# Feed-forward stage of a fused layer: one operand of VectorE's two-operand steps moved to PSUM, and the rows turned later

## The chip, the cores and the metric

The kernel runs on one core of a Trainium2 chip. The metric is device time of one execution in microseconds. Three runs of the kernel before gave 2776.95, 2766.67 and 2776.22 us, a median of 2776.22 us.

## The reference

The program is a long fused network on 4096 tokens of 256 features, all in float32: an attention block, a gated recurrence, a mixture of experts, then a block in hyperbolic space (Poincare ball), a linear-attention block, a GRU and a second mixture of experts. The stage that is changed is the second half of the hyperbolic block, `_L1_cond_ref`:

```python
def mobius_add(x, y):
    x2, y2, xy = sum(x*x), sum(y*y), sum(x*y)
    num = (1 + 2 * xy + y2) * x + (1 - x2) * y
    return num / (1 + 2 * xy + x2 * y2).clip(EPS)

attn_t = g_msa * logmap0(attn_out)
x = mobius_add(residual, expmap0(attn_t))
residual = x
xn = layer_norm(logmap0(x))
xm = expmap0(xn * (1 + sc_mlp) + sh_mlp)
ff = plin(plin(xm, w_f1, b_f1), w_f2, b_f2)   # plin(x) = expmap0(logmap0(x) @ w + b)
ff_t = g_mlp * logmap0(ff)
return mobius_add(residual, expmap0(ff_t))
```

`w_f1` is 256x1024 and `w_f2` 1024x256. All the maps reduce to a factor per token, worked out from norms and dot products. The last `mobius_add` above is done by the next stage of the kernel.

## The kernel before

The program is eight stages, one after another, each a block in which every engine has its own instruction list and waits on semaphores. The stage here is `stage_mlp`. It works on 4096 tokens as 8 groups of 512 (`GROUPS`; a group is 4 tiles of 128 tokens). Everything lives in SBUF, except that the gate rows come by DMA from DRAM, two groups ahead, issued by SyncE when the group two earlier has been gated.

For each group the work is this. VectorE finishes the attention output (`first`: a factor per token from a norm, then four 128x256 steps that scale and add the bias row `b_o`). GpSimd multiplies by the gate (`gated`) and then with the residual (`dot`, into `prod`). ScalarE takes squared lengths of both (`zlengths`, `vlengths`). VectorE sums the product per token (`products`), and works out the factors of the hyperbolic addition in class `MobiusChain`: `dve_lengths` and `dve_factors` are 6 and 22 steps on arrays of 128x4 elements, each waiting for the one before, with three looks at ScalarE for logarithms and exponentials (`act_second`, `act_length`). ScalarE scales the residual into `prod` (`residual`), VectorE adds and takes mean and variance (`add`), `NormChain` turns those into the factors of the layer norm (13 more small steps, three looks at ScalarE), and `normed` writes the normalised rows `xn`. TensorE turns the rows (`turn`, 8 transposes into banks 0 and 1), VectorE applies scale and shift (`modulated`: from PSUM to `uT` with a multiply, then `uT` in place with an add), ScalarE squares (`square`), TensorE sums over the features with a matrix of ones (`norms`, bank 2), VectorE bounds it (`bounded`), ScalarE takes a power (`factor`), VectorE scales (`scaled`, giving `uTs`). Then TensorE runs the two matrix products: 8 blocks `f1` into banks 4 to 7, which ScalarE moves to `f1T` and GpSimd squares and sums (`square(t, m)`, 15 steps, into `sqf`), and the second product `f2` into the same banks; at last a small product (`fn`, bank 3) gives the squared length of `f1T` for each token, and VectorE copies it out (`fnk`).

The stage is pipelined by hand. A prologue does groups 0 and 1; then round t (0 to 7) runs the products of group t, and for n = t+1 the turning, modulation and scaling, for a = t+2 the hyperbolic addition and the norm, for f = t+3 the step `first`. The order inside a round is written out for each engine:

- TensorE: f1 block 0, turn(n), blocks 1 to 7, norms(n), f2, fn. Turn waits for `xn` of group n, which VectorE wrote at the end of the round before.
- VectorE: modulated(n), products(a), lengths and factors(a), bounded(n), scaled(n), add(a) with the norm chain, normed(a), first(f), and the copy of fn(t).
- GpSimd: gated(a), dot(a), then the 15 squaring steps. `prod` is one buffer, so dot(a) waits until the addition of the group before has read it.

Lines: L1999 is the turning, L2005 norms, L2019 f1, L2028 f2, L2034 fn; on VectorE L1131 to L1165 are `MobiusChain`, L1068 to L1084 `NormChain`, L2144 first, L2148 products, L2158 to L2164 add, L2173 normed, L2179 and L2180 modulated, L2184 bounded, L2191 scaled, L2226 fnk; on ScalarE L2042 lengths, L2057 residual, L2061 square, L2070 the move of f1, L2074 that of f2; on GpSimd L1961 gated, L1969 dot, L1975 to L1979 the squaring.

## Time and profile before

| what | value |
|---|---|
| median of three runs | 2776.22 us |
| the profiled execution, its own time | 2771.3 us |
| its span in the trace | 2769.5 us |
| TensorE busy, share of the span | 2330.3 us, 84% |
| VectorE | 1482.5 us, 54% |
| ScalarE | 1014.7 us, 37% |
| GpSimd | 976.9 us, 35% |
| the stage, first instruction to last (from the timeline) | 1306.0 to 1660.4 us |
| its eight rounds, first f1 block to the last fn | 1348.8 to 1660.3 us |

Busy time of TensorE counts matmuls whose ends are modelled. The clock column of a window is the TensorE clock that was granted, as a share of 2.4 GHz; 0.50 is 1.2 GHz. In the timeline "idle before" is the idle time of the engine just before the row, with the instruction that ended it. A row of the timeline can hold several instructions of a kind (x8). The shares of busy time are averages over eight stages with different limits, so the stage has to be read by itself.

### The profile page before, as it was taken

Reading aid. Unit: us, or ns where it says so; the run is one execution under the profiler, and the core shown is the slowest. Engines: PE = TensorE matmul, PEld = TensorE weight load, DVE = VectorE, ACT = ScalarE, POOL = GpSimd, SP = SyncE. Lnnn points to the kernel's source line nnn. Section 1 sums busy time; section 2 is a strip of 40 time slices with the busy share of each in tenths; the row PEclk is TensorE's granted clock in tenths of the full one; section 3 lists DMA queues with packets and bytes.
Section 4 is the critical chain, followed back from the end, with each engine's and each line's share of the span. In section 5 each row is a group of like instructions: output and inputs, shape, how many; then the busy total and the mean of one; then the engine's idle time right before and its main releaser. Section 6 shows DMA issues by size and latency. Waiting matters only on the chain. (4 is left out here: it accounts for less than half of the span.)

```text
span 2769.5 us, 36762 instructions
## 1 busy us (share of the span) xinstructions
PE 2330.3 (84%) x12022; PEld 1562.5 (56%) x12022; DVE 1482.5 (54%) x3550; ACT 1014.7 (37%) x2417; POOL 976.9 (35%) x928
## 2 busy tenths in 40 slices
PE   5888888998994699996488983999998998996997
PEld 2545444333683366664255651556566777784876
DVE  3445457876336588886788816565631222232325
ACT  2222223443121265665343423454533333332330
POOL 3243343332457455553355651212110000018144
PEclk9999999999997799998699996999999999988998
DMA  6200000001298100001000001000001000003454
GB/s 216 86 0 0 0 0 1 0 0 63 88 293 248 30 1 0 0 0 46 20 16 8 16 0 30 19 24 23 9 35 69 0 0 0 0 20 129 141 172 148
DMA packets 85591, 135.13 MB, mean 49 GB/s; under 512 B 9186, under 2 KB 71011, under 8 KB 84323
## 3 DMA queue, kind: packets, MB, share of 16 engines
q1 hardware_dynamic: 73186, 100.12, 11.0%
q0 software_dynamic: 12288, 33.57, 3.9%
q8 instruction: 60, 0.98, 0.1%
q14 instruction: 57, 0.46, 0.1%
HBM read 76.90 MB, written 56.75 MB: 48 GB/s over the span
## 5 line engine op out<-in xcount | busy, mean ns | idle before, releaser
L349 POOL TENSOR_TENSOR sb<-sb 128x512 f32<-128x512 f32 x128 | 129.4, 1043 | 257.1 <-ACT sb L603 188.1
L2708 PEld LDWEIGHTS ps<-sb 128*128 128x128 f32 x1536 | 186.4, 191 | 54.6 <-DVE sb L2766 43.4
L2708 PE MATMUL ps<-sb 128*128 128x64 f32 x1536 | 191.8, 275 | 25.9 <-DVE sb L2766 24.1
L2680 POOL COPY sb<-sb 128x512 f32 x16 | 9.8, 612 | 362.6 <-DVE sb L2766 362.6
L1649 POOL TENSOR_TENSOR sb<-sb 128x512 f32<-128x512 f32 x128 | 129.5, 1046 | 4.1 <-ACT sb L1772 4.1
L2019 PE MATMUL ps<-sb 128*128 128x512 f32 x256 | 124.3, 643 | 3.5 <-DVE sb L2191 3.5
L2692 PE MATMUL ps<-sb 128*128 (+1 forms) x408 | 121.5, 404 | 2.4 <-PEq L2663 2.4
L2411 PE MATMUL ps<-sb 128*128 128x256 f32 x512 | 113.6, 381 | 6.2 <-ACT sb L2456 6.2
L2406 PE MATMUL ps<-sb 128*128 128x512 f32 x256 | 115.3, 605 | 3.5 <-ACT sb L2451 1.9
L2028 PE MATMUL ps<-sb 128*128 128x256 f32 x512 | 111.9, 379 | 0.8 <-ACT sb L2070 0.8
L2411 PEld LDWEIGHTS ps<-sb 128*128 128x128 f32 x512 | 96.2, 190 | 25.4 <-ACT sb L2456 12.8
L2307 POOL TENSOR_TENSOR sb<-sb 128x1024 f32<-128x1024 f32 x8 | 18.8, 2349 | 258.0 <-ACT sb L2428 258.0
L2028 PEld LDWEIGHTS ps<-sb 128*128 128x128 f32 x512 | 97.2, 190 | 17.8 <-issue 3.3
L2880 POOL DMA_INDIRECT sb<-ys,words x64 | 62.9, 983 | 123.0 <-DMA ys<-sb 57.0
L3104 DVE TENSOR_TENSOR sb<-sb 128x512 f32<-128x512 f32 x40 | 32.0, 801 | 123.2 <-ACT sb L3044 123.2
L2758 DVE TENSOR_TENSOR sb<-sb 128x128 f32<-128x128 f32 x64 | 18.7, 292 | 147.9 <-ACT sb L2741 147.9
L357 PE MATMUL ps<-sb 128*64 128x512 f32 x256 | 68.6, 660 | 31.1 <-POOL sb L349 22.7
L1727 PE MATMUL ps<-sb 128*128 128x512 f32 (+1 forms) x256 | 92.5, 506 | 0.0
L772 PE MATMUL ps<-sb 128*128 128x512 f32 x192 | 84.4, 596 | 6.2 <-DVE sb L917 5.3
L1276 POOL DMA_INDIRECT xs<-sb,words x64 | 62.1, 970 | 78.1 <-DVE words L1459 58.9
L2019 PEld LDWEIGHTS ps<-sb 128*128 128x128 f32 x256 | 52.3, 210 | 65.6 <-issue 60.5
L2406 PEld LDWEIGHTS ps<-sb 128*128 128x128 f32 x256 | 48.1, 192 | 65.5 <-issue 55.5
(428 smaller groups left out, 5713.5 us busy)
## 6 DMA issues: line engine op xcount, KB each, us to landing
sb<-xs SPq DMA_DIRECT2D x80, 256.0 KB, 3.7
ys<-sb SPq DMA_DIRECT2D x80, 256.0 KB, 2.6
xs<-sb SPq DMA_DIRECT2D x20, 512.0 KB, 15.0
sb<-gates SPq DMA_DIRECT2D x32, 256.0 KB, 4.8
sb<-w_exp SPq DMA_DIRECT2D x1, 4616.0 KB, 13.9
sb<-x SPq DMA_DIRECT2D x8, 512.0 KB, 3.8
xr<-sb SPq DMA_DIRECT2D x32, 128.0 KB, 2.9
sb<-xr SPq DMA_DIRECT2D x8, 512.0 KB, 4.3
```

The lines of the kernel that those rows point to most:

```text
L349: ins = pool.tensor_tensor(self.kb[:, m, b, :, :], bc(keys(m, b), 1, HH), bc(const(self.core, "head"), 2, NS), ALU.mult)
L357: ins = pe.matmul(self.core.bank(self.score_banks[m])[NS * b:NS * b + NS, :], queries(m, b), self.kb[:, m, b, :, :], start=True, stop=True)
L772: ins = pe.matmul(core.bank(2 * n + m), (Wf, Wi, Wh)[n][:, k, m * P:(m + 1) * P], X[:, k, t * GT:(t + 1) * GT], start=(k == 0), stop=(k == ...
L1649: ins = pool.tensor_tensor(kb[(i - 3) % 2][:, m, b, :, :], bc(qkT[(i - 3) % 2][:, 2 + m, b * NS:(b + 1) * NS], 1, HH), bc(const(core, "hea ...
L1727: ins = pe.matmul(core.bank(bank)[:, 0:hi - lo], uT[(i - 1) % 2][:, k, :], Wqkv[:, k, lo:hi], start=(k == 0), stop=(k == KD - 1))
L2019: ins = pe.matmul(core.bank(4 + m % 4), Wf1[:, k, m * P:(m + 1) * P], uTs[:, k, :], start=(k == 0), stop=(k == KD - 1))
L2028: ins = pe.matmul(core.bank(4 + j)[:, 0:D], f1T[:, m, j * P:(j + 1) * P], Wf2[:, m, :], start=(m == 0), stop=(m == KF - 1))
L2406: ins = pe.matmul(core.bank(4 + m % 4), W1[:, k, m * P:(m + 1) * P], uT1[:, k, :], start=(k == 0), stop=(k == KD - 1))
L2411: ins = pe.matmul(core.bank(4 + j)[:, 0:D], gT[:, m, j * P:(j + 1) * P], W2[:, m, :], start=(m == 0), stop=(m == KF - 1))
L2692: yield lambda n=n, m=m, k=k, dst=dst: pe.matmul(dst, W[n][:, k, m * P:(m + 1) * P], x(k), start=(m == 0 and k == 0), stop=False, skip_gro ...
L2708: ins = pe.matmul(gate(i, n)[:, m, :], W[n][:, KD + k, m * P:(m + 1) * P], x[:, k, :], start=False, stop=(k == KD - 1), skip_group_check=True)
L2880: pool.indirect_dma_start(pair[:, n, c, :], None, ys[v][:, :], bass.IndirectOffsetOnAxis(ap=posu[v][:, c * WTILES + n:c * WTILES + n + 1], ...
```

## The change

Four things are changed in `stage_mlp`, one of them through the class `MobiusChain`, which the next stage uses as well.

- PSUM operands. The bias row `b_o` is copied once into PSUM bank 3 (256 columns of it). `MobiusChain` gets six 128x4 arrays in the same bank (kk, den, tmp and copies of nv and sz, and q), so that each of its steps with two tensor operands has one in PSUM; a step that copies nv is added and the square of nv is kept from before its root as q; the fourth power step is written as two products. `modulated` multiplies in place in PSUM and the add reads from there. fn moves from bank 3 to bank 2, which it shares with norms, with waits for that.
- The rows are turned after f1 block 3 in place of block 0.
- GpSimd's products are made ahead: `prod` is two buffers, gated and dot run three groups ahead, and after the squaring steps of a round.
- The orders of VectorE and ScalarE in a round are written anew: on VectorE products(a), lengths(a), first(f) now stand ahead of modulated(n), and add(a) ahead of bounded(n) and scaled(n); the norm chain comes after those.

In the next stage (`stage_linear`) `MobiusChain` has no bank, and its arrays stay in SBUF; its count of steps goes from 25 to 26.

```diff
-    LINKS, FROM_DVE, FROM_ACT = 25, 2, 5
+    LINKS, FROM_DVE, FROM_ACT = 26, 2, 5
+    APART, CELLS = 1, 6
...
+        self.nvp, self.szp, self.q = self.nv, self.sz, h.work[9][:, sl]
+        if self.apart:
+            cell = lambda i: core.bank(bank)[:, TILES * i:TILES * (i + 1)]
+            self.kk, self.den, self.tmp, self.nvp, self.szp, self.q = (cell(i) for i in range(self.CELLS))
...
-        L(dve.tensor_scalar(self.sz, self.sz, 1.0, None, ALU.min))
-        L(dve.tensor_tensor(self.nv, self.vn2, self.sz, ALU.mult))
-        L(dve.tensor_tensor(self.nv, self.nv, self.sz, ALU.mult))
+        L(dve.tensor_scalar(self.szp, self.sz, 1.0, None, ALU.min))
+        L(dve.tensor_tensor(self.nv, self.vn2, self.szp, ALU.mult))
+        L(dve.tensor_tensor(self.nv, self.nv, self.szp, ALU.mult))
+        L(dve.tensor_scalar(self.q, self.nv, TINY, None, ALU.max))
...
+        if self.apart:
+            L(dve.tensor_copy(self.nvp, nv))
+        L(dve.scalar_tensor_tensor(tmp, e, 1.0, self.nvp, ALU.add, ALU.mult))
         L(dve.reciprocal(tmp, tmp))
         L(dve.scalar_tensor_tensor(kk, e, 1.0, tmp, ALU.subtract, ALU.mult))
-        L(dve.tensor_tensor(tmp, nv, nv, ALU.mult))
-        L(dve.tensor_scalar(e, tmp, -17.0 / 315, 2.0 / 15, ALU.mult, ALU.add))
+        L(dve.tensor_scalar(e, q, -17.0 / 315, 2.0 / 15, ALU.mult, ALU.add))
...
-        L(dve.tensor_tensor(self.kn, kk, nv, ALU.mult))
-        L(dve.tensor_tensor(self.kn, self.kn, self.kn, ALU.mult))
+        L(dve.tensor_tensor(kn, kk, nv, ALU.mult))
+        L(dve.tensor_tensor(den, kk, kn, ALU.mult))
+        L(dve.tensor_tensor(tmp, den, nv, ALU.mult))
...
-        b_o = core.at(HROWS + 3 * D, D)
+        b_o, b_row = core.bank(3)[:, 2 * P:2 * P + D], core.at(HROWS + 3 * D, D)
-        prod = core.at(WA + 7 * K1, TILES, D)
+        prod = [core.at(off, TILES, D) for off in (WA + 7 * K1, R2 + 6 * K1)]
-        mob = [MobiusChain(core, g, h, t) for t in range(GROUPS)]
+        mob = [MobiusChain(core, g, h, t, 3) for t in range(GROUPS)]
...
-                gated(0)
-                dot(0)
-                gated(1)
-                dot(1)
+                for a in range(3):
+                    gated(a)
+                    dot(a)
                 for t in range(GROUPS):
-                    a = some(t + 2)
-                    if a is not None:
-                        gated(a)
-                        dot(a)
                     for m in range(KF):
                         square(t, m)
+                    if t + 3 < GROUPS:
+                        gated(t + 3)
+                        dot(t + 3)
...
                 def turn(n):
                     pe.wait_ge(*g["xn"].done(n, TILES))
+                    if n:
+                        pe.wait_ge(*g["us"].done(n - 1, KD))
...
                 def norms(n):
                     pe.wait_ge(*g["usq"].done(n, 1))
+                    if n >= 2:
+                        pe.wait_ge(*g["fnk"].done(n - 2, 1))
...
-                        if m == 0 and n is not None:
+                        if m == 3 and n is not None:
                             turn(n)
...
                     pe.wait_ge(*g["f1q"].done(t, 1))
-                    if t:
+                    if n is not None:
+                        pe.wait_ge(*g["sb1"].done(n, 1))
+                    else:
                         pe.wait_ge(*g["fnk"].done(t - 1, 1))
...
-                        ins = pe.matmul(core.bank(3)[:, j:j + 1], sqf[0][:, j * P:(j + 1) * P], ones[:, 0:1], start=True, stop=True)
+                        ins = pe.matmul(core.bank(2)[:, j:j + 1], sqf[0][:, j * P:(j + 1) * P], ones[:, 0:1], start=True, stop=True)
...
-                        g["um"](dve, dve.tensor_tensor(u, core.bank(k, GB, NS), bc(adaT[:, 2 * SC_MLP + k, n * GB:(n + 1) * GB], 2, NS), ALU.mult), n)
-                        g["us"].mark(dve.tensor_tensor(u, u, bc(adaT[:, 2 * SH_MLP + k, n * GB:(n + 1) * GB], 2, NS), ALU.add), n)
+                        x = core.bank(k, GB, NS)
+                        g["um"](dve, dve.tensor_tensor(x, x, bc(adaT[:, 2 * SC_MLP + k, n * GB:(n + 1) * GB], 2, NS), ALU.mult), n)
+                        g["us"].mark(dve.tensor_tensor(u, x, bc(adaT[:, 2 * SH_MLP + k, n * GB:(n + 1) * GB], 2, NS), ALU.add), n)
```

The other steps of `dve_factors` keep their form, with `tmp`, `den`, `kk`, `q`, `nvp` and `szp` in PSUM. The order of VectorE's prologue and rounds:

```diff
+                g["row"](dve, dve.tensor_copy(b_o, b_row), 0)
                 first(0)
                 first(1)
                 products(0)
                 middle(0)
                 mob[0].dve_factors(dve, "weighed")
-                products(1)
                 add(0)
+                nrm[0].dve(dve, "nlink")
                 normed(0)
                 modulated(0)
+                products(1)
+                middle(1)
                 bounded(0)
                 scaled(0)
-                middle(1)
                 mob[1].dve_factors(dve, "weighed")
                 add(1)
+                nrm[1].dve(dve, "nlink")
                 normed(1)
                 first(2)
                 for t in range(GROUPS):
                     n, a, f = some(t + 1), some(t + 2), some(t + 3)
-                    if n is not None:
-                        modulated(n)
                     if a is not None:
                         products(a)
                         middle(a)
+                    if f is not None:
+                        first(f)
+                    if n is not None:
+                        modulated(n)
+                    if a is not None:
                         mob[a].dve_factors(dve, "weighed")
+                        add(a)
                     if n is not None:
                         bounded(n)
                         scaled(n)
                     if a is not None:
-                        add(a)
+                        nrm[a].dve(dve, "nlink")
                         normed(a)
-                    if f is not None:
-                        first(f)
                     dve.wait_ge(*g["fn"].done(t, 1))
```

ScalarE's round was f1(0), f1(1), vlengths(a), f1(2), f1(3), square(n), f1(4), act_second(a), f1(5), act_length(a), f1(6), f1(7), factor(n), f2(0), residual(a), f2(1), norm looks(a), f2(2), norm look(a), first(f), f2(3), zlengths(f). It becomes f1(0), vlengths(a), f1(1), act_second(a), f1(2), act_length(a), f1(3), first(f), f1(4), zlengths(f), f1(5), square(n), f1(6), f1(7), residual(a), factor(n), f2(0), f2(1), norm looks(a), f2(2), norm look(a), f2(3). In its prologue factor(0) moves behind act_second(1) and act_length(1).

## Rows read from the trace of the kernel before

**Rows 1.** Windows: prologue piece and one round; us busy and instructions, PEclk, DMA.

```profile
1340.00:1360.00 20.00, 7.57 (x8) 2.35 (x8) 10.66 (x49) 5.53 (x14) 0.00 (x0) 0.50 0.00 0
1473.60:1513.60 40.00, 34.07 (x119) 22.26 (x118) 33.16 (x75) 17.67 (x48) 22.68 (x17) 0.91 0.05 14
```

**Rows 2.** Timeline of TensorE in the stage: start us, us, line, count, idle before.

```profile
1348.83 3.78 PE L2019 MATMUL ps<-sb 128*128 128x512 f32 x4 [3.52 <-DVE sb L2191]
1364.46 1.97 PE L1999 MATMUL ps<-sb 128*128 128x128 f32 x8 [11.84 <-DVE sb L2173]
...
1395.31 1.96 PE L2019 MATMUL ps<-sb 128*128 128x512 f32 x4
...
1473.62 1.96 PE L2019 MATMUL ps<-sb 128*128 128x512 f32 x4
1481.52 1.97 PE L1999 MATMUL ps<-sb 128*128 128x128 f32 x8 [5.93 <-DVE sb L2173]
1483.28 14.11 PE L2019 MATMUL ps<-sb 128*128 128x512 f32 x28
1497.23 1.88 PE L2005 MATMUL ps<-sb 128*128 128x512 f32 x4
1498.94 13.98 PE L2028 MATMUL ps<-sb 128*128 128x256 f32 x64
...
1513.57 1.96 PE L2019 MATMUL ps<-sb 128*128 128x512 f32 x4
...
1630.63 13.98 PE L2019 MATMUL ps<-sb 128*128 128x512 f32 x32
```

**Rows 3.** Waits from round 0 on: who waited for whom, us, times, longest.

```profile
PE ps L1999 <- DVE sb L2173: 34.1, 6, 6.1
```

**Rows 4.** Groups by shape, whole stage: busy us, mean ns of one, idle before.

```profile
L1975 POOL TENSOR_TENSOR sb<-sb 128x512 f32<-128x512 f32 x64 | 69.9, 1092 | 33.2 <-ACT sb L2070 28.9
...
L2070 ACT ACTIVATE sb<-ps,sb 128x512 f32<-128x512 f32 x64 | 44.0, 687 | 32.4 <-PE ps L2019 30.9
L2180 DVE TENSOR_TENSOR sb<-sb 128x512 f32<-128x512 f32 x16 | 29.2, 1827 | 0.6
L2042 ACT ACTIVATE sb<-sb 128x256 f32<-128x256 f32 x49 | 20.4, 416 | 3.7 <-DVE sb L2144 2.5
...
L1969 POOL TENSOR_TENSOR sb<-sb 128x1024 f32<-128x1024 f32 x6 | 16.1, 2684 | 0.5
...
L2179 DVE TENSOR_TENSOR sb<-ps,sb 128x512 f32<-128x512 f32 x16 | 10.9, 682 | 2.3 <-PE ps L1999 2.3
...
L2061 ACT ACTIVATE sb<-sb 128x1024 f32<-128x1024 f32 x8 | 8.4, 1048 | 5.7 <-DVE sb L2180 5.7
...
L1148 DVE TENSOR_SCALAR sb<-sb 128x4 f32<-128x4 f32 x7 | 6.2, 892 | 0.2
...
L1072 DVE COPY sb<-sb 128x4 f32<-128x4 f32 x8 | 1.3, 163 | 0.0
...
L2226 DVE COPY sb<-ps 128x4 f32<-128x4 f32 x8 | 1.2, 155 | 39.4 <-PE ps L2034 39.4
```

**Rows 5.** Timeline of the factor chain while GpSimd is idle (prologue, group 1).

```profile
1351.10 0.16 DVE L1144 SCALAR_TENSOR_TENSOR sb<-sb 128x4 f32<-128x4 f32 x1 [0.81 <-ACT sb L1119]
...
1354.69 0.16 DVE L1162 TENSOR_TENSOR sb<-sb 128x4 f32<-128x4 f32 x1
```

**Rows 6.** Timeline of the same engine in round 2, GpSimd working.

```profile
1456.78 0.16 DVE L1144 SCALAR_TENSOR_TENSOR sb<-sb 128x4 f32<-128x4 f32 x1
...
1466.90 0.86 DVE L1162 TENSOR_TENSOR sb<-sb 128x4 f32<-128x4 f32 x1
...
1472.69 1.66 DVE L2158 SCALAR_TENSOR_TENSOR sb<-sb 128x256 f32<-128x256 f32 x4
...
1475.99 0.16 DVE L1068 TENSOR_TENSOR sb<-sb 128x4 f32<-128x4 f32 x1
...
1480.08 1.38 DVE L2173 TENSOR_SCALAR sb<-sb 128x256 f32<-128x256 f32 x4
```

More of the change, by code:

```diff
@@ L1964, in dot @@
                     pool.wait_ge(*g["vg"].done(a, 1))
-                    if a >= 2:
-                        pool.wait_ge(*g["added"].done(a - 1, TILES))
-                    elif a:
-                        pool.wait_ge(*g["xvr"].done(0, 1))
-                    g["xvp"].mark(pool.tensor_tensor(prod, v[a % 2], group(XR, a), ALU.mult), a)
+                    g["xvp"].mark(pool.tensor_tensor(prod[a % 2], v[a % 2], group(XR, a), ALU.mult), a)
                 def square(t, m):
@@ L2091, in _ @@
                 square(0)
-                factor(0)
                 mob[1].act_second(act)
                 mob[1].act_length(act)
+                factor(0)
                 residual(1)
@@ L2122, in _ @@
                     f2(t, 0)
-                    if a is not None:
-                        residual(a)
                     f2(t, 1)
@@ L2147, in products @@
                     dve.wait_ge(*g["xvp"].done(a, 1))
-                    g["xvr"](dve, dve.tensor_reduce(mob[a].xv, prod, AX.X, ALU.add), a)
+                    g["xvr"](dve, dve.tensor_reduce(mob[a].xv, prod[a % 2], AX.X, ALU.add), a)
                 def middle(a):
@@ L2210, in _ @@
                     n, a, f = some(t + 1), some(t + 2), some(t + 3)
+                    if a is not None:
+                        products(a)
+                        middle(a)
+                    if f is not None:
+                        first(f)
                     if n is not None:
@@ L2213, in _ @@
                     if a is not None:
-                        products(a)
-                        middle(a)
                         mob[a].dve_factors(dve, "weighed")
+                        add(a)
                     if n is not None:
@@ L2220, in _ @@
                     if a is not None:
-                        add(a)
+                        nrm[a].dve(dve, "nlink")
                         normed(a)
-                    if f is not None:
-                        first(f)
                     dve.wait_ge(*g["fn"].done(t, 1))
-                    g["fnk"].mark(dve.tensor_copy(h.tn2[:, t * TILES:(t + 1) * TILES], core.bank(3)[:, 0:TILES]), t)
+                    g["fnk"].mark(dve.tensor_copy(h.tn2[:, t * TILES:(t + 1) * TILES], core.bank(2)[:, 0:TILES]), t)
 X4T = R2
```

49 lines of the change are left out of this document (24 added, 25 removed).

## The prediction

> **What bounds the kernel now.** The page of the profile gives TensorE as the busiest engine, but its shares run over eight stages, so I went to the stage itself. First the timeline of TensorE: round 3 begins at 1473.62 with f1 block 0 and round 4 at 1513.57, so a round takes 39.95 us. In it TensorE works without a gap except in one place: after block 0 it sits idle for 5.93 us until the rows of the next group are normalised, then turns them [rows 2]. The waits say that this is the rule: six such waits, 34.1 us together, and no other wait of TensorE of that size in the rounds [rows 3]. In round 0 the same wait is 11.84 us [rows 2]. So every round ends on VectorE's list: fn(t-1) ends, VectorE still has its norm chain and `normed` to do, and the transposes wait for them.
>
> Why VectorE is late is in the groups by shape and in its timeline. It is busy 33.16 of the 40.00 us of a round, GpSimd 22.68 [rows 1]. A step on 128x4 elements takes 0.16 us where only one operand can meet GpSimd or GpSimd is idle, but the mean of L1148 is 0.89 us, and the add of `modulated` (L2180, both operands in SBUF) takes 1.83 us where its neighbour of the same size with one operand in PSUM (L2179) takes 0.68 [rows 4]. The same chain L1144 to L1162 takes 3.59 us in the prologue, GpSimd idle [rows 5], and 10.12 us in round 2 [rows 6]. GpSimd's steps are 1.09 us (L1975) and 2.68 us (L1969) long [rows 4], and VectorE's waits have just such lengths. So VectorE waits for GpSimd's current instruction on about every second step.
>
> The idle time has a second price. Four matmuls of f1 take 3.78 us in the stretch where the granted clock is 0.50 (1.2 GHz) and 1.96 us in a round [rows 1, 2]. After the idle gap the 28 matmuls of round 3 take 14.11 us [rows 2], where 28 of the 32 that run unbroken in round 7 would take 28 / 32 x 13.98 = 12.23; so the gap costs up to another 1.9 us.
>
> **The change, part by part.** *PSUM operands.* In `dve_factors` all steps from the new copy on have at most one tensor in SBUF. I price them at the uncontended spacing, 3.59 us for 18 steps, 0.20 each [rows 5]: 23 steps 4.6 us, against 10.12 us for L1144 to L1162 alone; saved 6.5 us of VectorE a round. `modulated`: 2 x (1.83 - 0.69) = 2.3 us. In `dve_lengths` about 2 us at most, since two of its steps and two of `first` still go from SBUF to SBUF and can wait up to one GpSimd step (1.09) each. Added: two small steps a group (7 + 23 against 6 + 22), 0.4 us, and one copy of the bias row. No row shows VectorE writing to PSUM. Reading from it costs nothing: 0.155 us for L2226 against 0.163 for L1072 [rows 4]; that is the nearest row, so I take 0 for writing too. From below, -0.008 us a step; from above, a second full 0.16 us on each of some 12 writing steps, 1.9 us of VectorE a round. The Trainium skill says otherwise (VectorE: DVE Perf Modes, the section on the TRN2 errata): its table gives a VectorE operation a fixed 58 cycles from SBUF and 120 from PSUM, 65 ns more each by its clock. With some 30 such steps a round an estimate by that page is 2 us more of VectorE a round; this trace does not agree, as the two copies above show, and the sum goes by the rows.
>
> *VectorE's round by this:* 33.2 - 6.5 - 2.3 - 2 + 0.4 = 22.8 us of work, and 6.8 us of looks at ScalarE that remain [rows 1], 29.6. What is still two-operand in SBUF (`add`, `scaled`, the norm chain) now partly falls under GpSimd's squaring and its two long products, which moved behind it: `add` and what follows take 3.3 us from 1472.69 to 1475.99 with GpSimd idle [rows 6], and could be held by one or two instructions, 1.1 to 5. I take 2. VectorE's round is then about 31.6 us, where it was the bound at 39.
>
> *Turning after block 3.* TensorE's own round, from the rows: f1 13.8 us, turning 1.76 (1481.52 to 1483.28), norms 1.71, f2 and fn 14.63 (1498.94 to 1513.57) [rows 2]: 31.9 us. The turning now stands 4 / 8 x 13.8 = 6.9 us into the round, three blocks (5.2 us) later than before. VectorE's chain ends some 8 us earlier as well, so the 5.7 us wait is gone in all six rounds, and with it the slow stretch behind it.
>
> *What is late next: norms(n).* It needs `modulated(n)`, which now has products(a), lengths(a) and first(f) ahead of it. Worked out from the start of the round: ScalarE moves block 0 at 1.9 to 2.6 (0.69), takes the four lengths at 0.54 each (0.42 plus its accumulator read) until 4.8 [rows 4]; lengths(a) with two looks at ScalarE and ten small steps until about 8.5; first(f) waits until ScalarE has moved block 3 (block done at 6.9 + 0.2, behind the looks), and its factor and four steps end at about 12; modulated 4 x 0.69 ends at 14.8; ScalarE's square 1.05 [rows 4] at 16. TensorE wants norms at 6.9 + 1.8 + 6.9 = 15.6. So it is late by 0.4 us if VectorE starts with the round, and by 1 to 2 where VectorE comes in 3 or 4 us late from its norm chain, which its 31.6 us and the remaining collisions allow. I take 1.3: 33.2 us for rounds 1 to 4. Round 5 has no first(f), 32; round 6 has only modulated and scaling, 31.5. bounded(n), now behind add(a), ends at about 26 and scaled(n) at 29 to 31: under f2, whose end is at 31. Should `add` lose another 3 us, the next round's block 0 and fn wait as long. The turning needs `xn` at 6.9 of the next round; VectorE has it at 2 to 5.
>
> *GpSimd.* Its 15 steps follow ScalarE's moves and end at about 21, then gated and dot of group t+3 (no longer than 2.68 each [rows 4]) at 27; they are wanted at 2.6 of the next round. SyncE's gate rows are asked for when the group two earlier is gated, a round ahead: hidden, and a transfer a round late would cost ScalarE's four lengths directly.
>
> *Prologue and round 0.* The chain to `xn(1)` loses products(1) and the ScalarE wait behind it and gains the bias copy: the turning of group 1 can start 2.7 us earlier than 1364.46, and now stands behind four blocks, so half of the 11.84 us stays idle. But then modulated(1) has products(2), lengths(2) and first(3) ahead of it, and these wait for GpSimd's two products of group 2 (5 us, from about 1364.5). Followed through: products(2) end at 1370.8, lengths 1373, first(3) 1377.7, modulated(1) 1380.4, norms at 1381.5, where they stood some 2.5 us earlier. With f2 and a little slow clock behind the gap round 1 starts at 1398.5 instead of 1395.3: 3 us lost.
>
> *Next stage.* One more small step in each of 8 groups, 1.6 us at most; its bound is elsewhere, I take 0.
>
> **Sum.** Six rounds take 1630.63 - 1395.31 = 235.3 us [rows 2]. New: 4 x 33.2 + 32 + 31.5 = 196.3, saved 39; lost in round 0, 3; round 7 as before. That is -36 us: the profiled execution would go from 2771.3 to 2735, and the median of the runs, which lies 5 us above it, from 2776.2 to 2740.
>
> **The rivals.**
> - *TensorE alone bounds* (12%). VectorE comes back with the round and norms never wait: 6 x 31.8 = 191, saved 44, nothing lost in round 0: 2731 us. For it: the uncontended chain; against it: the order in front of modulated(n).
> - *The wait moves to norms* (18%). Each collision left ahead of modulated(n) (four SBUF steps, up to 1.1 us each) is met, and VectorE starts 5 us late: norms wait 4 to 5 us in rounds 1 to 4. 4 x 36.3 + 32 + 31.5 = 208.7, less 3: -24, 2752 us. It would also show the slow clock again.
> - *The change does not do what it says* (8%): steps with one operand in PSUM still wait for GpSimd, say because the SBUF result shares its way. L2179 at 0.68 among busy GpSimd speaks against it. Then only the later turning gains, and the new order eats it at norms: rounds of about 38, 2768 us.
> - *Slower* (4%). VectorE becomes the bound through writing to PSUM. Its round of 31.6 must pass 39.2: 7.6 us on about 30 small steps, 0.25 us each more than the 0.16 they take. At 0.35 us each the rounds are 42 us in four cases, and the time is 2790. Only the lack of a row with such a write leaves it room.
>
> My forecast has 58%. About 0.5% of the time (14 us) is what a measurement of this kernel can tell from no change. Faster by more than that: the forecast and the first two rivals, 0.88; within it 0.08; slower 0.04. The likeliest case alone spans 2731 to 2748 (norms late by 0 or 3 us, round 0 lost 0 or 5); the range of 8 in 10 reaches to the first two rivals with the spread of the runs, 2724 to 2760.
>
> **What would show it.** In the profile after: the small steps of `dve_factors` at 0.16 us all through; both steps of modulated near 0.69; no wait of TensorE for `normed` in rounds 1 to 6; a short wait of 0 to 2 us before norms; rounds of 32 to 34 us; a granted clock near 1.0 in the rounds; round 1 starting about 3 us later. The prediction is wrong if the small steps that write to PSUM take 0.3 us or more, if `add` or `scaled` hold up fn, or if a gap before norms of over 4 us brings the slow clock back.

## The result, and the profile after

Four runs of the changed kernel gave 2727.75 to 2731.01 us, a median of 2730.1 us, against 2773.98 us of the kernel before (2766.67 to 2776.95, four runs): a ratio of 0.9842, 95% interval 0.9831 to 0.9854. The profiled execution took 2730.61 us, where that of before took 2771.3.

The page of the kernel after, its first part, with the busy time of each engine:

```profile
span 2728.8 us, 36802 instructions
...
PE 2321.2 (85%) x12022; PEld 1558.0 (57%) x12022; DVE 1438.0 (53%) x3575; ACT 1014.1 (37%) x2417; POOL 974.1 (36%) x928
```

Of VectorE's busy time 44.5 us went, nearly all in this stage (241.44 to 197.31 us in windows over it), and the span lost 40.7 us. The timeline of TensorE in the kernel after (start us, us, line, count, idle before with its releaser), round 0 and round 3; L2003 turns, L2011 is norms, L2025 f1, L2034 f2, L2042 fn:

```profile
1347.26 9.43 PE L2025 MATMUL ps<-sb 128*128 128x512 f32 x16 [3.65 <-DVE sb L2199]
1360.64 1.97 PE L2003 MATMUL ps<-sb 128*128 128x128 f32 x8 [3.96 <-DVE sb L2180]
1365.00 5.72 PE L2025 MATMUL ps<-sb 128*128 128x512 f32 x8 [2.40 <-ACT sb L2078]
1371.52 3.70 PE L2025 MATMUL ps<-sb 128*128 128x512 f32 x8 [0.79 <-ACT sb L2078]
1379.51 3.52 PE L2011 MATMUL ps<-sb 128*128 128x512 f32 x4 [4.29 <-ACT sb L2069]
...
1397.49 7.11 PE L2025 MATMUL ps<-sb 128*128 128x512 f32 x16
...
1461.06 7.11 PE L2025 MATMUL ps<-sb 128*128 128x512 f32 x16
1468.01 1.04 PE L2003 MATMUL ps<-sb 128*128 128x128 f32 x8
1468.88 7.03 PE L2025 MATMUL ps<-sb 128*128 128x512 f32 x16
1477.41 1.98 PE L2011 MATMUL ps<-sb 128*128 128x512 f32 x4 [1.50 <-ACT sb L2069]
...
1493.85 7.11 PE L2025 MATMUL ps<-sb 128*128 128x512 f32 x16
```

Round 3 takes 1493.85 - 1461.06 = 32.79 us, where it took 39.95 [rows 2]. There is no wait ahead of the turning any more; what is left is a wait of 1.50 us before norms, for ScalarE's square of `modulated`. Round 0 runs from 1347.26 to 1397.49, 50.23 us against 46.48 [rows 2]. Inside it TensorE now waits four times: before the turning, twice for ScalarE's moves of f1, and before norms.

The window of round 3 (busy us of TensorE, weight load, VectorE, ScalarE, GpSimd, granted clock, DMA), to be laid beside [rows 1]:

```profile
1461.10:1493.90 32.80, 31.30 (x118) 20.64 (x118) 26.58 (x74) 17.57 (x48) 22.31 (x17) 1.00 0.06 17
```

VectorE's busy time fell from 33.16 to 26.58 us, with two small steps more to do, and GpSimd's hardly moved (22.68 to 22.31). So what went was VectorE's waiting inside its own instructions. The clock is 1.00 (2.4 GHz) where the round of before had 0.91. The groups by shape in the kernel after, over the stage (busy us, mean ns of one, idle before), in the order add, normed, first, scaled, the two steps of modulated, then small steps:

```profile
L2166 DVE SCALAR_TENSOR_TENSOR sb<-sb 128x256 f32<-128x256 f32 x32 | 38.9, 1274 | 2.2 <-ACT sb L2065 2.2
...
L2152 DVE SCALAR_TENSOR_TENSOR sb<-sb,ps 128x256 f32<-128x256 f32 x32 | 13.2, 475 | 0.3
L2199 DVE SCALAR_TENSOR_TENSOR sb<-sb 128x512 f32<-128x512 f32 x16 | 12.3, 809 | 11.7 <-ACT sb L2074 11.7
...
L2187 DVE TENSOR_TENSOR ps<-ps,sb 128x512 f32<-128x512 f32 x16 | 11.1, 692 | 8.2 <-PE ps L2003 8.1
L2188 DVE TENSOR_TENSOR sb<-ps,sb 128x512 f32<-128x512 f32 x16 | 11.1, 691 | 0.5
...
L1142 DVE TENSOR_SCALAR sb<-sb 128x4 f32<-128x4 f32 x8 | 6.1, 767 | 0.3
...
L1160 DVE TENSOR_TENSOR ps<-ps,sb 128x4 f32<-128x4 f32 x8 | 1.4, 170 | 0.3
L1141 DVE TENSOR_SCALAR ps<-sb 128x4 f32<-128x4 f32 x8 | 1.3, 166 | 0.3
L1150 DVE COPY ps<-sb 128x4 f32<-128x4 f32 x8 | 1.3, 157 | 0.8 <-ACT sb L1124 0.8
```

The small steps that write to PSUM take 157 to 170 ns, beside 155 and 163 for the two copies that write to SBUF [rows 4]. The add of modulated fell from 1827 to 691. But `add` (L2166), which keeps two operands in SBUF, rose: four of its steps took 1.66 us [rows 6], and now its mean is 1274 ns. The timeline of round 3 in the kernel after, VectorE and GpSimd around it:

```profile
1463.39 2.10 DVE L2180 TENSOR_SCALAR sb<-sb 128x256 f32<-128x256 f32 x4
...
1469.54 1.02 DVE L1130 TENSOR_SCALAR sb<-sb 128x4 f32<-128x4 f32 x1
...
1476.18 0.16 DVE L1150 COPY ps<-sb 128x4 f32<-128x4 f32 x1
...
1480.45 0.16 DVE L1173 TENSOR_TENSOR sb<-sb,ps 128x4 f32<-128x4 f32 x1
1480.48 1.27 POOL L1983 TENSOR_TENSOR sb<-sb 128x512 f32<-128x512 f32 x1
1480.81 6.31 DVE L2166 SCALAR_TENSOR_TENSOR sb<-sb 128x256 f32<-128x256 f32 x4 [0.20 <-ACT sb L2065]
1481.83 1.10 POOL L1979 TENSOR_TENSOR sb<-sb 128x512 f32<-128x512 f32 x1
1483.02 1.33 POOL L1981 TENSOR_TENSOR sb<-sb 128x512 f32<-128x512 f32 x1
1484.31 2.53 POOL L1969 TENSOR_TENSOR sb<-sb 128x1024 f32<-128x1024 f32 x1
```

The whole chain of 23 factor steps takes 4.4 us while GpSimd works, against 10.12 for fewer steps before [rows 6]. The four steps of `add` then end one by one as GpSimd's four instructions end: 6.31 us for work of 1.66 [rows 6]. Two steps that read only one tensor, but read and write SBUF, are held as well: the four of `normed` (L2180) take 2.10 us where they took 1.38 [rows 6], and L1130, a step on 128x4 in `first`, takes 1.02.

### The profile page after: what moved, and what is told of

It is laid out like the page before. It is cut to its first block and busy times, and to the rows that moved or that the text cites. A ratio compares the mean times of both kernels' runs of the same rounds, so it can differ in the third digit from the quotient of the medians.

```text
span 2728.8 us, 36802 instructions
## 1 busy us (share of the span) xinstructions
PE 2321.2 (85%) x12022; PEld 1558.0 (57%) x12022; DVE 1438.0 (53%) x3575; ACT 1014.1 (37%) x2417; POOL 974.1 (36%) x928
## 5 line engine op out<-in xcount | busy, mean ns | idle before, releaser
L349 POOL TENSOR_TENSOR sb<-sb 128x512 f32<-128x512 f32 x128 | 129.5, 1043 | 257.4 <-ACT sb L603 188.6
L2721 PEld LDWEIGHTS ps<-sb 128*128 128x128 f32 x1536 | 186.4, 191 | 54.6 <-DVE sb L2779 43.4
L1657 POOL TENSOR_TENSOR sb<-sb 128x512 f32<-128x512 f32 x128 | 129.6, 1044 | 6.4 <-ACT sb L1780 6.4
L2025 PE MATMUL ps<-sb 128*128 128x512 f32 x256 | 117.7, 614 | 6.8 <-DVE sb L2199 3.7
L2419 PE MATMUL ps<-sb 128*128 128x512 f32 x256 | 113.6, 598 | 4.7 <-ACT sb L2469 2.8
L2034 PE MATMUL ps<-sb 128*128 128x256 f32 x512 | 111.9, 379 | 0.8 <-ACT sb L2078 0.8
L2424 PEld LDWEIGHTS ps<-sb 128*128 128x128 f32 x512 | 96.1, 190 | 25.4 <-ACT sb L2469 12.9
L2034 PEld LDWEIGHTS ps<-sb 128*128 128x128 f32 x512 | 97.3, 190 | 18.1 <-issue 2.7
L1979 POOL TENSOR_TENSOR sb<-sb 128x512 f32<-128x512 f32 x64 | 67.7, 1058 | 73.6 <-ACT sb L2078 69.7
L772 PE MATMUL ps<-sb 128*128 128x512 f32 x192 | 84.4, 596 | 6.2 <-DVE sb L917 5.3
L2025 PEld LDWEIGHTS ps<-sb 128*128 128x128 f32 x256 | 48.8, 197 | 66.1 <-issue 53.6
```

The source lines that it names most:

```text
L349: ins = pool.tensor_tensor(self.kb[:, m, b, :, :], bc(keys(m, b), 1, HH), bc(const(self.core, "head"), 2, NS), ALU.mult)
L772: ins = pe.matmul(core.bank(2 * n + m), (Wf, Wi, Wh)[n][:, k, m * P:(m + 1) * P], X[:, k, t * GT:(t + 1) * GT], start=(k == 0), stop=(k == ...
L1657: ins = pool.tensor_tensor(kb[(i - 3) % 2][:, m, b, :, :], bc(qkT[(i - 3) % 2][:, 2 + m, b * NS:(b + 1) * NS], 1, HH), bc(const(core, "hea ...
L1979: g["squares"](pool, pool.tensor_tensor(sqf[min(m, 1)], f1T[:, m, :], f1T[:, m, :], ALU.mult), t)
L2025: ins = pe.matmul(core.bank(4 + m % 4), Wf1[:, k, m * P:(m + 1) * P], uTs[:, k, :], start=(k == 0), stop=(k == KD - 1))
L2034: ins = pe.matmul(core.bank(4 + j)[:, 0:D], f1T[:, m, j * P:(j + 1) * P], Wf2[:, m, :], start=(m == 0), stop=(m == KF - 1))
```

## The experiments

Two theories. *Operands*: VectorE's steps with two operands in SBUF waited for GpSimd's running instruction, and with one in PSUM they don't; all of the gain is this. *Orders* (the rival): what pays is where the work stands, above all the turning after block 3, which gives VectorE three more blocks of time. Beside them, questions on terms of the sum: what `add`'s collisions cost, what holds round 0, what the early products and the second buffer bring.

The first f1 block of round 0 lies up to 11 us earlier or later from one profiled execution to the next (1345 to 1356 us), and what follows the last fn takes from 1105 to 1113 us, so one whole time says little about a few microseconds in this stage. So I also read each trace from the first f1 block of round 0 to the last fn, from the timeline of TensorE, in the same way as for the two kernels above. Each ratio below is against runs of the kernel before made beside that experiment (their medians lie between 2772.45 and 2777.2 us), so between experiments the ratios are compared, or these rounds:

```
                              round 0  rounds 1-6   all eight   median us
before                          46.5     235.3        311.4      2773.98
after                           50.2     191.2        271.1      2730.10
operands alone                  47.9     205.1        282.6      2740.32
orders alone                    56.7     229.3        315.6      2776.35
before, turning after block 3   45.8     228.9        304.4      2766.41
before, GpSimd relieved         47.0     186.2        262.8      2727.29
after, turning after block 0    50.2     204.1        283.9      2747.28
after, residual in PSUM         51.8     186.5        267.9      2727.00
after, round 0 reordered        50.0     191.2        270.7      2731.02
after, products in old place    50.1     191.2        270.9      2730.96
after, one product buffer       50.4     191.3        271.3      2732.39
residual in PSUM and round 0    41.0     194.8        265.4      2729.81
after, only MobiusChain in PSUM 55.0     211.4        296.0      2759.90
old orders, residual in PSUM    47.9     187.3        264.9      2727.96
```

**1. The operands alone**, in the old orders, with the turning after block 0. The edit is the kernel before with the new `MobiusChain`, `b_o`, `modulated` and fn of the change, and its waits for them:

```diff
+        b_o, b_row = core.bank(3)[:, 2 * P:2 * P + D], core.at(HROWS + 3 * D, D)
+        mob = [MobiusChain(core, g, h, t, 3) for t in range(GROUPS)]
...
+                        g["um"](dve, dve.tensor_tensor(x, x, bc(adaT[:, 2 * SC_MLP + k, n * GB:(n + 1) * GB], 2, NS), ALU.mult), n)
```

> The kernel before with only the PSUM operands (bias row, product, six factor arrays, the small product moved to bank 2); turning after block 0 and all orders as before. Theory A, VectorE's round is the bound because its small steps wait for GpSimd: VectorE's round loses some 9 to 10 us, more than the 5.7 us that TensorE waits, so the wait for the normalised rows falls to 0 to 1 us a round, factor chain 3.6 us in place of 10.1, and the time is 2730 to 2742 us. Theory B, the later turning and the new orders make the gain: the small steps are faster but the wait of TensorE stays at 3 us or more, 2755 us or above.

Measured: 2740.32 us, ratio 0.989 (0.9871 to 0.991), in the range, though the wait that is left is 2.9 us in three of the rounds, and up to 3.6, not 0 to 1. The chain of factors runs at 0.16 to 0.19 us a step, and the wait ahead of the turning (L2009) is what remains of the old one. The timeline of TensorE of this kernel, rounds 2 and 3:

```profile
1436.28 1.09 PE L2009 MATMUL ps<-sb 128*128 128x128 f32 x8 [2.89 <-DVE sb L2187]
...
1470.44 1.09 PE L2009 MATMUL ps<-sb 128*128 128x128 f32 x8 [2.91 <-DVE sb L2187]
```

30 of the 44 us that the change saved in rounds 1 to 6 come from the operands, without a line moved. VectorE still ends the rounds, which take about 34.2 us: its `add` takes a mean of 1123 ns, and it waits 2.18 us for GpSimd's dot.

**2. The orders alone.** The kernel after, with `MobiusChain`, the bias row and modulated back in SBUF. (The chain keeps its new form, one step longer than before, and fn stays in bank 2.)

```diff
-        mob = [MobiusChain(core, g, h, t, 3) for t in range(GROUPS)]
+        mob = [MobiusChain(core, g, h, t) for t in range(GROUPS)]
```

> The changed kernel with all operands back in SBUF; later turning, products ahead and new orders stay. Theory A: the chain of small steps is back at 9 to 11 us a group, VectorE's round at 38 to 40 us, and the gain is gone: 2765 to 2785 us. Theory B: at least half of the gain stays, 2750 us or less.

Measured: 2776.35 us, ratio 1.0016 (1.0004 to 1.0028), no gain. The timeline of TensorE, round 2:

```profile
1460.32 1.04 PE L2003 MATMUL ps<-sb 128*128 128x128 f32 x8
...
1476.03 3.38 PE L2011 MATMUL ps<-sb 128*128 128x512 f32 x4 [7.80 <-ACT sb L2069]
```

The wait ahead of the turning is gone and stands, longer, ahead of norms: products, lengths and first meet GpSimd before modulated comes. Rounds 1 to 4 take 41.1 to 42.1 us. Rounds 5 and 6, in which VectorE has less to do, fall to 32.6 and 31.1, but round 0 is 10 us longer, and the eight rounds together come out 4 us longer than before. It is my rival "the wait moves to norms", in the kernel without the operands.

**3. The later turning alone**, in the kernel before:

```diff
-                        if m == 0 and n is not None:
+                        if m == 3 and n is not None:
```

> The kernel before with one edit: the rows are turned after block 3 in place of block 0. Theory A: TensorE's wait for the normalised rows nearly vanishes (0 to 1 us), but VectorE's round is still 39 us, so the same idle time turns up where TensorE next waits for VectorE (the scaled input of the next round): 2768 to 2776 us, within 0.3% of before. Theory B: blocks 1 to 3 fill 5.2 of the 5.7 us, 2735 to 2750 us.

Measured: 2766.41 us, ratio 0.9977 (0.9967 to 0.9987), 1.6 us below my range. The wait is broken into pieces, and not where I had expected them: at the scaled input TensorE waits 0.30 us. The timeline of TensorE, round 1 (L2019 is f1, L2028 f2):

```profile
1400.54 3.70 PE L2019 MATMUL ps<-sb 128*128 128x512 f32 x8 [0.30 <-DVE sb L2191]
1406.61 1.98 PE L2019 MATMUL ps<-sb 128*128 128x512 f32 x4 [2.37 <-ACT sb L2074]
1410.36 1.98 PE L2019 MATMUL ps<-sb 128*128 128x512 f32 x4 [1.76 <-ACT sb L2074]
...
1424.33 14.08 PE L2028 MATMUL ps<-sb 128*128 128x256 f32 x64 [1.74 <-ACT sb L2070]
```

f1 now runs on to banks that ScalarE has not emptied, because ScalarE's list waits for VectorE. Rounds 1 to 5 stay at 38 to 40 us, and only round 6, in which VectorE has no hyperbolic addition, falls to 33.7: VectorE's work is the bound, and a later use doesn't make it less.

**4. GpSimd relieved, in the kernel before.** If the collisions are the cause, it must also help to make GpSimd's instructions short. The squaring works on 16 of its 512 columns; the kernel leaves out the rest of the squared lengths of `f1T`.

```diff
-                    g["squares"](pool, pool.tensor_tensor(sqf[min(m, 1)], f1T[:, m, :], f1T[:, m, :], ALU.mult), t)
+                    g["squares"](pool, pool.tensor_tensor(sqf[min(m, 1)][:, 0:FEW], f1T[:, m, 0:FEW], f1T[:, m, 0:FEW], ALU.mult), t)
```

> The kernel before, VectorE's instructions untouched, with GpSimd's 15 squaring steps a group done on 16 of the 512 columns and zero elsewhere (the lengths of the hidden rows come out too small). Theory A, GpSimd's instructions hold up VectorE's: small steps at 0.16 to 0.2 us, chain near 4 us, rounds of 32 to 34 us, 2732 to 2745 us. Rival: the small steps are slow for another reason (ScalarE or TensorE traffic, semaphores), they stay at 0.5 us or more and the time within 0.5% of before.

Measured: 2727.29 us, ratio 0.9829 (0.9807 to 0.9851), below the range. Six rounds of 31.03 us with no wait of TensorE, in the old orders and all operands in SBUF. The groups of this kernel, two small steps of the factors:

```profile
L1148 DVE TENSOR_SCALAR sb<-sb 128x4 f32<-128x4 f32 x9 | 1.5, 169 | 0.3
L1144 DVE SCALAR_TENSOR_TENSOR sb<-sb 128x4 f32<-128x4 f32 x9 | 1.5, 164 | 9.1 <-ACT sb L1119 9.1
```

L1148, 892 ns before [rows 4], takes 169. A shorter list of GpSimd could also help by handing over its results sooner, but in the kernel before neither VectorE nor TensorE has a wait in these rounds that ends on a GpSimd instruction, and number 12 reaches nearly the same rounds with GpSimd's work in full. So the whole excess of a round over TensorE's own 31.03 us was GpSimd's hold on VectorE. For rounds in which TensorE keeps its work this is also the floor: 49 us of the six rounds can be had, of which the change got 44.

**5. The kernel after with the turning after block 0.**

```diff
-                        if m == 3 and n is not None:
+                        if m == 0 and n is not None:
```

> The changed kernel with the rows turned after block 0 again. Theory A: VectorE has the normalised rows ready 4.4 us into the round, so TensorE waits 2 to 3 us before turning in rounds 2 to 5, part of which it gets back as the wait before norms (1.2 to 1.5 us) goes: 2732 to 2740 us. Rival, the later turning is what frees TensorE: the old wait of 5 us or more is back, 2755 us or more.

Measured: 2747.28 us, ratio 0.9911 (0.9896 to 0.9926); the profiled execution took 2738.24, the other three about 2747.5. A miss by 7 us, between my range and the rival's: the waits are as long as expected, but both stay. Rounds 2 to 5 wait 2.53 us ahead of the turning and rounds 1 to 4 up to 1.00 more before norms; rounds 2 to 5 take 33.8 to 36.3 us each. With the operands in PSUM and `add` still colliding, the later turning is worth 12.9 us of rounds.

**6. The kernel after with the scaled residual in PSUM**, so that `add` has one operand there. ScalarE writes it into banks 0 and 1, which are free once modulated has read them:

```diff
+        scaled_x = lambda j: core.bank(j // 2)[:, j % 2 * D:(j % 2 + 1) * D]
...
+                    if a:
+                        act.wait_ge(*g["us"].done(a - 1, KD))
...
-                        g["xa"].mark(act.activation(prod[a % 2][:, j, :], XR[:, a * TILES + j, :], ACT.Copy, scale=mob[a].A[:, j:j + 1]), a)
+                        g["xa"].mark(act.activation(scaled_x(j), XR[:, a * TILES + j, :], ACT.Copy, scale=mob[a].A[:, j:j + 1]), a)
```

> The changed kernel, with the scaled residual written by ScalarE to PSUM banks 0 and 1, which are free between modulated(n) and the next turning, so that the add (L2166, mean 1.27 us against 0.48 without GpSimd) has one operand in SBUF only. The add waits for both tiles of a bank, not one. Theory A: the add is back at 0.48 us a step, VectorE's round is 3 us shorter, the wait before norms in rounds 2 to 4 falls from 1.2 to 1.5 us to about 0.4, and the time by 2 to 5 us, 2725 to 2728. Rival: what sets norms is ScalarE's list and not VectorE's return, then the add gets faster and the time stays within 1.5 us of the changed kernel, 2730.

Measured: 2727.0 us, ratio 0.9834 (0.9821 to 0.9848). The groups of this kernel, scaled and add:

```profile
L2202 DVE SCALAR_TENSOR_TENSOR sb<-sb 128x512 f32<-128x512 f32 x16 | 27.7, 1773 | 11.7 <-ACT sb L2077 11.7
...
L2169 DVE SCALAR_TENSOR_TENSOR sb<-sb,ps 128x256 f32<-128x256 f32 x32 | 13.2, 475 | 5.9 <-ACT ps L2068 5.9
```

`add` falls from 1274 to 475 ns, and the waits before norms go: rounds 1 to 6 at 31.03 to 31.11. But collisions have partly moved on: `scaled`, the next step with two operands in SBUF, rises from 809 to 1773, where f2 covers it. Round 0 gets 1.6 us longer. In whole time it can't be told from the change (the intervals overlap).

**7. Round 0 reordered.** In round 0 alone VectorE does modulated(1) first, and ScalarE moves blocks 0 to 3 and squares ahead of group 2's lengths:

```diff
+                    if n is not None and t == 0:
+                        modulated(n)
```

> The changed kernel with another order in round 0 only: VectorE does modulated(1) ahead of products(2), lengths(2) and first(3), and ScalarE moves the first four f1 blocks between the residual and first(2), and squares for norms(1) before the lengths of group 2. Theory A: round 0 (50.2 us from its first block to that of round 1) loses its waits of 2.4, 0.8 and 4.3 us for ScalarE, and the slow clock behind them in part: 42 to 46 us, the time 4 to 8 us less, 2722 to 2726. Rival: the chain of group 2 (gated, lengths, factors), now later by 3 us, is what round 1 waits for, and the gain is under 2 us.

Measured: 2731.02 us, ratio 0.9858 (0.9841 to 0.9875), and round 0 as before at 49.95 us. The timeline of TensorE, round 0:

```profile
1358.22 1.97 PE L2003 MATMUL ps<-sb 128*128 128x128 f32 x8 [3.24 <-DVE sb L2189]
...
1367.44 1.88 PE L2011 MATMUL ps<-sb 128*128 128x512 f32 x4
1378.57 15.58 PE L2034 MATMUL ps<-sb 128*128 128x256 f32 x64 [9.25 <-ACT sb L2078]
```

The wait before the turning stays, and the three for ScalarE became one of 9.25 us ahead of f2: ScalarE's move of blocks 4 to 7 stands behind its looks for group 2. A miss: the order that I took for the cause was only the first of two.

**8. The products in their old place** in GpSimd's list, with two buffers kept.

```diff
-                    if t + 3 < GROUPS:
-                        gated(t + 3)
-                        dot(t + 3)
```

> The changed kernel with GpSimd's order as before: gated(t+2) and dot(t+2) at the start of round t, ahead of the squaring. Theory A: they end 5 us into the round and run beside VectorE's norm chain, whose steps have both operands in SBUF; products and the chain come 2 to 3 us later, norms waits 3 to 5 us in rounds 1 to 4: 2738 to 2752 us. Rival: making them ahead is worth nothing, since the add then meets fewer of GpSimd's long steps: within 3 us of 2730.

Measured: 2730.96 us, ratio 0.9847 (0.9832 to 0.9863). It was no test. Written out, GpSimd's list of the stage is the same, instruction for instruction: gated and dot of t+3 at the end of round t are those of (t+1)+2 at the head of round t+1. The kernel before has this order too, so "products ahead" names no change of GpSimd's list. What makes them earlier is only that first(f), for which they wait, stands earlier on VectorE, and that dot no longer waits for the addition before.

**9. One product buffer** in the kernel after, with dot waiting for that addition:

```diff
+                    if a:
+                        pool.wait_ge(*g["added"].done(a - 1, TILES))
```

> The changed kernel with one product buffer: dot(a) waits until the addition of group a-1 has read it. Theory A: in a round the addition of the group before ends at 26 us, just when GpSimd comes from the squaring, so the wait costs GpSimd under 2 us and TensorE nothing: the eight rounds within 1 us of 271.1 us, time 2728 to 2734. Rival: the second buffer is what lets lengths and products start with the round; without it the wait before norms grows, 2738 us or more.

Measured: 2732.39 us, ratio 0.9844 (0.9828 to 0.986), as expected; every round as in the kernel after within 0.2 us. The second buffer brings nothing, since `add` now ends within 0.2 us of where GpSimd comes to dot anyway.

**10. The residual in PSUM and the whole of round 0 written anew** (number 6, with ScalarE's moves of blocks 4 to 7 ahead of the looks of number 7, and VectorE's order to match):

```diff
+                f1(0, 4)
+                square(1)
+                f1(0, 5)
+                vlengths(2)
...
+                modulated(1)
+                products(2)
+                middle(2)
+                bounded(1)
```

> The run with the residual in PSUM, with round 0 written anew: modulated(1) first, then products(2), lengths(2), bounded(1), first(3), scaled(1); ScalarE moves all eight f1 blocks as they come, with the looks for group 2 between them. Theory A: TensorE's 9.3 us wait in round 0 was ScalarE's list, blocks 4 to 7 behind group 2's lengths and looks; round 0 falls from 50 to about 41 us, of which 3 to 4 us come back as a wait of round 1 for the normalised rows of group 2: eight rounds in 261 to 265 us, 2719 to 2725. Rival: VectorE's chain of group 2 is the bound whatever ScalarE does, and the eight rounds stay at 267 us or more.

Measured: 2729.81 us, ratio 0.9835 (0.9822 to 0.9849), 5 us above my range, and no gain over number 6 (0.9834). Round 0 falls to 41.0 us, as expected, but round 1 rises to 39.4, by 8.3 us where I had allowed 3 to 4: norms wait 3.76 us there, and the granted clock over the round is 0.91. That group 2's work, which I pushed back in round 0, is what comes late is my reading of it. The two rounds together take 80.4 us against 82.9 in number 6. That most of round 0's length is the filling of the pipeline, which must be done somewhere, fits this, but two orders do not show it.

**11. Only `MobiusChain` in PSUM**: the kernel after with the bias row and modulated back in SBUF.

```diff
-        b_o, b_row = core.bank(3)[:, 2 * P:2 * P + D], core.at(HROWS + 3 * D, D)
+        b_o = core.at(HROWS + 3 * D, D)
```

> The changed kernel with only the six factor arrays in PSUM; bias row and modulated with both operands in SBUF, as before. Theory A: first and modulated stand ahead of norms and beside GpSimd's squaring, so their big steps wait for it, up to 1.2 us for one in two: 2 to 4 us more ahead of norms, rounds 2 to 4 at 34 to 36 us: 2738 to 2748. Rival: the small steps are all that matters, within 3 us of 2730.

Measured: 2759.9 us, ratio 0.9949 (0.9933 to 0.9964), 12 us above my range, and 25 us lost over the eight rounds. The timeline of VectorE in round 2, and below it that of TensorE:

```profile
1450.58 5.33 DVE L2152 SCALAR_TENSOR_TENSOR sb<-sb 128x256 f32<-128x256 f32 x4
1455.83 0.68 DVE L2187 TENSOR_TENSOR sb<-ps,sb 128x512 f32<-128x512 f32 x1
1456.55 1.04 DVE L2188 TENSOR_TENSOR sb<-sb 128x512 f32<-128x512 f32 x1
```

```profile
1423.24 2.66 PE L2011 MATMUL ps<-sb 128*128 128x512 f32 x4 [3.93 <-ACT sb L2069]
...
1460.17 3.78 PE L2011 MATMUL ps<-sb 128*128 128x512 f32 x4 [3.94 <-ACT sb L2069]
```

The four steps of first take 5.33 us in place of 1.66. Before, they stood where GpSimd was quiet; the new order puts them amid its squaring and ahead of modulated, and it is the bias row in PSUM that makes this place cheap. Over the stage a step of first has a mean of 1238 ns in place of 475, and the add of modulated 976 in place of 691: 3.1 us a group against 0.6. Behind the wait of 3.9 us the granted clock is lower (0.91 over round 2, 1.00 over round 3 of the kernel after): norms' four matmuls take 3.78 us, the level of 1.2 GHz, and norms and f2 together take 2.6 us longer.

**12. The old orders with all operands**: number 1 with the residual in PSUM as well. If the orders only make up for `add`'s collisions, this must reach the changed kernel.

```diff
-                        g["added"].mark(dve.scalar_tensor_tensor(XM[:, a * TILES + j, :], v[a % 2][:, j, :], mob[a].B[:, j:j + 1], prod[:, j, :], ALU.mult, ALU.add), a)
+                        g["added"].mark(dve.scalar_tensor_tensor(XM[:, a * TILES + j, :], v[a % 2][:, j, :], mob[a].B[:, j:j + 1], scaled_x(j), ALU.mult, ALU.add), a)
```

> The kernel before with the PSUM operands alone, and the scaled residual in PSUM banks 0 and 1 as well, so that the add no longer meets GpSimd; turning after block 0 and all orders as before. Theory A: the orders of the change only pay for the collisions that it leaves in the add (5.25 us for four steps in the run with PSUM operands alone, 1.67 without GpSimd); with these gone VectorE's round is 31 us, TensorE's wait for the rows falls from 2.9 to 0.5 us or less, rounds 31 to 32 us and round 0 48 us: eight rounds in 264 to 270 us, against 271.1 of the changed kernel, time 2723 to 2731. Rival: the late norm chain at the end of VectorE's list keeps TensorE waiting 2 us or more whatever the add does: eight rounds at 276 us or more, 2735 us or more.

Measured: 2727.96 us, ratio 0.9821 (0.9808 to 0.9835), as expected. The timeline of TensorE, round 2, with the turning (L2010) after block 0:

```profile
1435.00 1.96 PE L2032 MATMUL ps<-sb 128*128 128x512 f32 x4
1436.80 1.04 PE L2010 MATMUL ps<-sb 128*128 128x128 f32 x8
1437.67 12.18 PE L2032 MATMUL ps<-sb 128*128 128x512 f32 x28
1449.69 1.88 PE L2018 MATMUL ps<-sb 128*128 128x512 f32 x4
...
1466.03 1.96 PE L2032 MATMUL ps<-sb 128*128 128x512 f32 x4
```

There is no wait at all in this round, 1466.03 - 1435.00 = 31.03 us; rounds 4 to 6 take 31.2 to 31.5. Round 0 takes 47.9 us, where it took 46.5 before and takes 50.2 in the changed kernel. The eight rounds are 6 us shorter than in the changed kernel; in whole time the two can't be told apart.

## Why the prediction was right, and where its terms were off

The forecast was 2740 us, 36 less; it became 2730.1, 44 less (40.7 between the profiled executions), inside the range and below the likeliest case's own lower end of 2731 by a hair. Of the 40.7, six rounds gave 44.1 and round 0 took back 3.75. Round 0 began 1.6 us earlier, and the rest of the kernel took 1.2 longer; both are less than what differs between the other traces.

The time is nearly that of the rival "TensorE alone bounds" (2731), but its mechanism did not come: norms wait in three rounds, and round 0 is longer. That the number fell there has two causes. The sum of the rounds was 5.1 us too high, by the terms below. And I added 5 us because the median of the runs lay so far above the profiled execution; after the change the median (2730.1) lies by the profiled execution (2730.61). No run shows that offset to be more than the spread of single executions.

- *The mechanism held.* Number 4 removes most collisions on GpSimd's side, number 1 on VectorE's, and both take the rounds down; number 2 keeps them and gains nothing. But "two operands in SBUF" is too narrow for it: L1148, my own example [rows 4], reads a single tensor from SBUF and writes to SBUF, and number 4 brings it to 169 ns. The rival "does not do what it says" is out with number 1.
- *Writing to PSUM costs next to nothing*, as taken: 157 to 170 ns beside 155 and 163 [rows 4]. The "slower" rival, which needed 0.25 us more on each step, is out. The Trainium skill's table (VectorE: DVE Perf Modes, the section on the TRN2 errata), by which a step from PSUM has 65 ns more, does not hold for these small steps: L1160, which reads a tensor from PSUM, takes 170 ns.
- *The factor chain* was priced at 4.6 us and took 4.4.
- *VectorE's round* was to lose 10.4 us of busy time and get 2 back in collisions; it lost 6.6 (33.16 to 26.58). The steps moved to PSUM saved what was forecast or more, but steps that stay in SBUF at both ends now stand beside GpSimd: 4.65 us came back in `add`, 0.7 in `normed`, and 0.85 in L1130, one of the two small steps of `first` that I had named as able to wait (1.02 us; the same step took 0.17 at 1442.44 in the kernel before).
- *The turning* was the term of TensorE's sum most off. I took 1.76 us from a row that stood behind a wait, at a low clock [rows 2]; in a stretch at 2.4 GHz it takes 0.87 (1468.01 to 1468.88). TensorE's own round is 31.0 and not 31.9: 4.9 us of what the sum of 196.3 had above the measured 191.2, with round 6, which I had put at 31.5, below my own 31.9.
- *Norms late by 1.3* was right in size in rounds 2 to 4 (1.16, 1.50 and 1.49 us); round 1, where I had taken 1.3 as well, has no such wait. Rounds 2 to 4 take another 0.3 us each beyond wait and own round, which makes up for most of that.
- *`add`* was priced at 2 us of collisions, from 1.1 to 5. It was 4.65 (6.31 less 1.66). f2 covers it, but not for nothing: it makes VectorE start the next round late. Number 6 puts its price at 4.7 us over the six rounds, that is, all of the waits before norms.
- *The bias row* I gave a copy as its cost and no gain. Number 11 shows that the order leans on it: without it and modulated in PSUM, 25 us go. In the sum the omission did no harm, since both edits were in.
- *Round 0*: the forecast of 3 us lost meant the start of round 1, and this came 2.2 us later (1397.49 against 1395.31). Round 0 itself is 3.75 us longer. The turning's wait kept a third (3.96 of 11.84), where I had taken half. *The products ahead* and the second buffer, which I treated as a part of the change, gain nothing: numbers 8 and 9.
- *What the later turning and the new orders are worth* I had not separated. Beside the operands they save 14 us of rounds and cost 2 in round 0 (number 1 against the kernel after); once `add` has an operand in PSUM too they save less than 1 us and cost 4 (number 12 against number 6). The orders hide collisions that can also be removed.

Open is whether number 12 is faster than the change in whole time; the ratios 0.9821 and 0.9842 have intervals that meet. So is why the stage's start drifts, and what the longer chain costs the next stage, which no run separates.

## What to carry to other kernels

When a chain of small steps runs slower beside a busy neighbour, look at the same steps where the neighbour is idle, and price the remedy from there; then test the cause from both sides, by taking the operands away from the shared way and by making the neighbour's work short. Remove the contention first and judge the orders afterwards: here a new order was worth 14 us over six rounds with `add` left contended and under 1 without that. And take a duration for the sum from a stretch that runs at the clock which the new kernel will have.

## What the runs showed of the hardware beyond this

- A `tensor_scalar` from SBUF to SBUF waits for GpSimd even on 128x4, though it reads one tensor: L1142 has a mean of 767 ns, while the same kind of step from SBUF to PSUM just ahead of it (L1141) has 166. The Trainium skill has the rule (SBUF — State Buffer, the section Who interferes with whom): copies and `tensor_scalar` can run in a mode that takes both ports. This trace agrees on `tensor_scalar`; a copy from SBUF to SBUF beside a running GpSimd is in none of its rounds that I read.
- Statistics over 256 elements (mean 407 ns in the kernel after, 412 before) and the reduction of 1024 (1209 and 1208) take the same time in both kernels, and stand beside GpSimd's instructions without a sign of waiting.
- A collision removed comes back at the next step that can collide: add 1274 to 475 ns, scaled 809 to 1773 in the same edit.
- Behind waits of 1.2 to 1.5 us norms' four matmuls take 1.98 us (kernel after), where they take 1.88 unbroken at 2.4 GHz; behind 3.9 us they take from 2.66 to 3.78 (number 11), the latter with a granted clock of 0.50, or 1.2 GHz, over 1460.20 to 1463.80 us.
